# One-hots of the second edge pass made by VectorE instead of ScalarE in a two-layer graph network

**Profile.** The page is one execution under the profiler, slowest core; times in us unless marked ns, Lnnn a source line. Parts: engine busy times, 40 slices in busy tenths (PEclk is TensorE's granted clock), DMA queues, the critical chain, the costliest instruction groups (busy, mean ns, idle before and its releaser), DMA issues. The chain is left out here.

```text
span 3563.0 us, 49277 instructions
## 1 busy us (share of the span) xinstructions
PE 3359.1 (94%) x14664; PEld 2300.2 (65%) x14664; DVE 2323.5 (65%) x6000; ACT 1104.2 (31%) x2648; POOL 1989.9 (56%) x1984
## 2 busy tenths in 40 slices
PE   5999999999989899999999999998999999979998
PEld 4888888888844466666666643454554454459987
DVE  7332232322364698888888863789888888865655
ACT  3200000000000000000000002887999899843444
POOL 0677777777273566666666664765666666610000
PEclk9999999999987999999999998999999999989999
DMA  3333333333243455555555563997999899854553
GB/s 136 126 115 125 115 127 125 116 125 127 86 133 104 142 153 158 158 157 158 158 158 156 159 166 101 277 262 218 265 269 263 258 264 260 253 140 150 177 172 116
DMA packets 350225, 599.31 MB, mean 168 GB/s; under 512 B 62952, under 2 KB 196352, under 8 KB 349452
## 3 DMA queue, kind: packets, MB, share of 16 engines
q0 software_dynamic: 127536, 350.62, 35.2%
q1 hardware_dynamic: 221736, 244.85, 21.0%
q10 hardware_dynamic: 692, 0.68, 0.1%
HBM read 436.64 MB, written 159.29 MB: 167 GB/s over the span
## 5 line engine op out<-in xcount | busy, mean ns | idle before, releaser
L547 POOL DMA_INDIRECT region_k<-table,lists x1328 | 1341.2, 1010 | 862.6 <-PE ps L1462 699.9
L1462 PE MATMUL ps<-region_k,rings 128*128 128x512 f32 x2656 | 1445.2, 631 | 8.1 <-DMA region_k<-table,lists 4.8
L514 POOL DMA_INDIRECT sorted<-region_k,rings x625 | 626.3, 1002 | 283.1 <-issue 190.0
L1472 PEld LDWEIGHTS ps<-rings,region_k 128*128 128x128 f32 x2048 | 302.7, 192 | 446.1 <-issue 418.0
L1317 PE MATMUL ps<-w_hi,x_hi 128*128 128x512 f32 x1360 | 530.7, 390 | 34.1 <-DVE w_lo L761 34.1
L773 DVE TENSOR_TENSOR region_s<-ps,rings 128x512 f32<-128x512 f32 x280 | 193.6, 692 | 543.1 <-PE ps L1319 543.1
L1318 PE MATMUL ps<-w_lo,x_hi 128*128 128x512 f32 x1360 | 529.9, 390 | 0.0
L1319 PE MATMUL ps<-w_hi,x_lo 128*128 128x512 f32 x1360 | 529.8, 390 | 0.0
L1168 DVE TENSOR_TENSOR region_a<-ps,region_a 128x512 f32 x664 | 454.9, 685 | 110.9 <-PE ps L1462 101.0
L1462 PEld LDWEIGHTS ps<-region_k,rings 128*128 128x128 f32 x2656 | 417.9, 197 | 39.9 <-issue 33.6
L1152 DVE SCALAR_TENSOR_TENSOR rings<-rings,region_k,ps 128x128 f32<-128x128 f32 x1024 | 352.2, 344 | 117.8 <-DMA matrix<-rings 82.4
(11 more groups left out here) (287 smaller groups left out, 3674.6 us busy)
## 6 DMA issues: line engine op xcount, KB each, us to landing
table<-region_s SPq DMA_DIRECT2D x160, 512.0 KB, 2.8
matrix<-rings SPq DMA_DIRECT2D x1024, 64.0 KB
region_b<-matrix SPq DMA_DIRECT2D x80, 640.0 KB, 3.9
region_k<-table,lists POOLq DMA_INDIRECT x1328
sorted<-region_k,rings POOLq DMA_INDIRECT x625, 2.1
region_b<-in_wrelT_dram SPq DMA_DIRECT2D x8, 1024.0 KB
region_k<-in_wrelT_dram SPq DMA_DIRECT2D x8, 1024.0 KB
region_b<-in_xT_dram SPq DMA_DIRECT2D x1, 5000.0 KB, 14.7
```

Source lines behind the costliest of these rows:

```text
L514: pool.indirect_dma_start(sorted0[:, :], bass.IndirectOffsetOnAxis(ap=place_i[:, j:j + 1], axis=0), records[:, j, :], None).then_inc(s_put ...
L547: pool.indirect_dma_start(gathered[:, slot, :], None, tables[n][:, :], bass.IndirectOffsetOnAxis(ap=idx_of[n][:, c - n * CH:c - n * CH + 1 ...
L1462: nc.tensor.matmul(psum[pair % BANKS], hot, gathered[:, slot, :], start=(c % 2 == 0), stop=(c % 2 == 1)).then_inc(s_prod, 1)
L1472: nc.tensor.matmul(ps_inc(c, k), hotS[:, k % KRING, :], hotW[:, k % KRING, :], start=True, stop=True).then_inc(s_inc, 1)
```

**Timings so far.**

| what | value |
|---|---|
| time, median of 3 runs | 3562.73 us (3560.36 to 3570.93) |
| the profiled execution | 3564.83 us, span 3563.0 us |
| TensorE matmul, busy | 3359.1 us (94%) |
| VectorE, busy | 2323.5 us (65%) |
| ScalarE, busy | 1104.2 us (31%) |
| GpSimd, busy | 1989.9 us (56%) |
| mean granted TensorE clock | 0.974 |

**Reference program.**

```python
H_all = jnp.einsum('rod,nd->rno', W_rel, input) + b_rel[:, None, :]
msg_to_heads = H_all[rel, tails]
msg_to_tails = H_all[rel + R, heads]
agg = segment_sum(msg_to_heads, heads, N) + segment_sum(msg_to_tails, tails, N)
x = layernorm(x + relu(h_self + agg))
...
deg = segment_sum(w, dst, n)               # second layer, self-loops appended
norm = dinv[src] * w * dinv[dst]
out = segment_sum(h[src] * norm[:, None], dst, n)
```

**Modification.** In the second pass ScalarE no longer makes the lane one-hots: its function `hots`, which made four with an `Abs` activation each (through `equal`) and one `Relu` over all four, goes. VectorE's `hots`, one comparison over four chunks of lanes, now runs for the steps of both passes, at the same place of VectorE's loop as in the first. TensorE waits for the one semaphore in both passes. ScalarE keeps the one-hots of the block sources, and gets a wait on the products of the edges at every step of the second pass.

```diff
@@ scalar
-            def hots(step):
-                h = step - HALVES
-                if step == HALVES:
-                    act.wait_ge(s_lists[1], 1)
-                act.wait_ge(s_prod, (step - 1) * HALF)
-                equal(onehot[:, step % 2], lane1[:, h * HALF:(h + 1) * HALF], s_hot1)
...
             for step in range(HALVES - 1, 2 * HALVES):
-                if step + 1 < 2 * HALVES:
-                    hots(step + 1)
+                if step * HALF > CH:
+                    act.wait_ge(s_prod, step * HALF)
@@ vector
             for c in range(2 * CH):
-                if c % HALF == 0 and c // HALF + 1 < HALVES:
+                if c % HALF == 0 and c // HALF + 1 < 2 * HALVES:
                     hots(c // HALF + 1)
                 hot_blocks(c + EARLIER)
@@ tensor
                 if k == 0:
-                    if step < HALVES:
-                        pe.wait_ge(s_hot, step + 1)
-                    else:
-                        pe.wait_ge(s_hot1, step - HALVES + 1)
+                    pe.wait_ge(s_hot, step + 1)
```

More of the change, by code:

```diff
@@ L339, in build @@
         s_hotS = sem("s_hotS")
-        s_hot1 = sem("s_hot1")
         s_apart = sem("s_apart")
```

**Effect.** The edit cost 0.95% of the run time.

The changed kernel took 3599.17 us (median of 4 runs, 3595.2 to 3604.96) against 3566.06 us (3560.36 to 3570.93, 4 runs) of the kernel before: a ratio of 1.0095, 95% interval 1.0072 to 1.0118. It is 33 us slower. The profiled execution of the changed kernel took 3604.96 us, the longest of its four, with a span of 3603.1 us; that of before took 3564.83 us, with a span of 3563.0. So the two traces lie 40 us apart and the medians 33, and some 7 us of what the traces differ by can be chance.

What follows compares the result with a forecast made beforehand. The prediction took TensorE to wait for VectorE, not ScalarE, where edge chunks and block products run together. Four tenths of 94 us added VectorE work, 38 us, and nothing for the pass's start gave 3600 us, 8 in 10 between 3572 and 3640.

Steps and rivals of the forecast that it cites:

- It becomes slower, to 3600 us: Whole kernel: predicted 3600 us, 8 times in 10 between 3572 and 3640; slower had a chance of 0.80.
- The size of the added work: Where edge chunks and block products run together: 152 steps add about 94 us to VectorE, about 0.155 us a chunk.
- VectorE's idle time is nearly used up, over half of it waits for stores: Same stretch: VectorE's work goes from 1.24 to 1.40 us a chunk under a 1.44 us pace; idle time about 110 us.
- Four tenths of the added work come through: Same stretch: regular added work is absorbed better than a lumpy addition, so 38 of 94 us lengthen the kernel.
- The trial behind the three quarters: At 2400 to 2500 us, degree sums add 17.0 us to VectorE; nine chunks or 13 us less get done.
- Nothing for the start of the pass, and nobody waits for ScalarE: Second pass: its start, where VectorE has room, changes nothing; taking 176.4 us off ScalarE gives back almost nothing.
- The way to no loss: Same stretch: if stores pace the loop, their waits shrink by the comparisons' time; near 3560 us; within 0.3% had 0.13.

**Why the prediction was right, and which of its steps missed.**

The main cause of the slowdown: where edge chunks and block products run together, VectorE already set the pace, and the comparison gives it 90 us more to do (865.8 us busy, was 775.7). Half of that was absorbed by its waits for the stores of earlier block sums, which fell from 82.4 to 38.3 us; the stretch grew by 44.9 us in the traces, from 899.3 to 944.2. With the comparison alone added and ScalarE's work left in place the kernel lost 45 us, 1.0112 times the time before. With 14 buffers for the sums in place of 6, so that hardly any wait for a store was there to shrink, the change cost 80 us. The traces speak against two other causes: the granted clock of the stretch was 0.99 in both kernels, and TensorE's matmuls waited 1.2 us for gathered rows before the change and 2.3 us after it.

Point by point:

- **It becomes slower, to 3600 us.** Measured 3599.2 us. It was forecast 34 to 37 us above the kernel before, whose median was 3562.7 us then and 3566.1 us with one more run; it came 33 us above. That the total came within 1 us is in part luck: the four runs of the changed kernel spread over 10 us, and two terms of the sum are doubtful, as said below.
- **The size of the added work**, 0.69 us a comparison less 0.07 us of overlap, 94 us in all. Right: one takes 0.686 us in the stretch, and VectorE's busy time grew by 90.2 us, 0.59 us for each of 154. That is a net figure: beside the 105.7 us of the comparisons, the block one-hots took 320.3 us where they had taken 328.4. The Trainium skill, "VectorE: DVE Perf Modes", in its section on the trn2 errata of SBUF-source operations, gives an fp32 `tensor_tensor` add (N + 151) / 0.96 ns, 691 ns for 512 elements; the trace agrees, with a median of 691 ns for this comparison.
- **VectorE's idle time is nearly used up, over half of it waits for stores.** The share was right: of 123.6 us that it was not busy (110 had been put), 82.4 us were waits for stores, 9 us waits for TensorE, and nearly all the rest short gaps ahead of the sums. But it was not used up, 78.4 us of it stayed. Only the store waits gave way; what was left beside them stayed between 40 and 44 us in all six traced kernels: the two, the one with the comparison alone, the one with the comparison later in the loop, and the two with 14 buffers. So a work of 1.24 us a chunk under a pace of 1.44 us was not 0.2 us of slack: work, gaps and store waits together were the pace.
- **Four tenths of the added work come through.** This factor was a choice, put below the three quarters that came through of a burst of degree sums. In the traces it was 44.9 of 90.2 us, one half. But they lie 7 us further apart than the medians; if that surplus lay in the stretch, the share is 37.9 of 90.2 us, four tenths. The runs can't part the two. The trial behind the three quarters was not clean: in its window the granted clock was 0.91, against 1.00 in the windows around it and 0.99 over the whole stretch, so a part of the matmuls missing there may be the clock's, which the regular addition, at 0.99, didn't pay. Nor is the share a constant: with hardly any store waits left, 87.5 of 91.1 us came through.
- **Nothing for the start of the pass, and nobody waits for ScalarE.** This step failed, by some 3 us. At the start of the second pass TensorE waited for ScalarE's first one-hots, as their source view in the kernel before, 2000 to 2247 us, shows:

```profile
who waited for it (us, times):
  PEld ps L1462: 3.9, 1
  PE ps L1462: 3.1, 1
```

These rows are one wait, seen by the weight load and by the matmul behind it. In the timelines, the kernel before has a gap ahead of its second pass, and the changed kernel goes from the last chunk of the first pass into the second without one (start in us, duration in us, engine, line, operation):

```profile
2171.26 0.30 PEld L1462 LDWEIGHTS ps<-region_k,rings 128*128 128x128 f32 x2 [3.91 <-ACT rings L634]
2171.26 2.15 PE L1462 MATMUL ps<-region_k,rings 128*128 128x512 f32 x3 [3.09 <-ACT rings L634]
```

```profile
2164.27 7.97 PE L1451 MATMUL ps<-region_k,rings 128*128 128x512 f32 x18
```

The same gap of 3.1 us is in all three kernels with ScalarE's one-hots, and in none of the three with VectorE's. The block products began at 2246.9, 2249.2 and 2249.1 us in the former, and at 2240.3, 2245.7 and 2242.2 us in the latter, about 6 us earlier in the mean. The gap explains half of that. Most of the rest was there before the second pass began: the last chunk of the first started at 2167.1 us in the kernel before and 2164.3 in the changed one, and between 2163.6 and 2168.0 in the six, with no order by who makes the one-hots of the second pass.

In the traces, then, the stretch cost 44.9 us, the start gave back 6.6, and behind the stretch 1.8 us were lost: 40.1 us, where the forecast had 38 us for the stretch and nothing else. The stretch lost more than forecast and the start gave something back, which helped the total.

- **The way to no loss**, that the stores pace the loop and their waits shrink by all that the comparisons take. Half of it is what happened. Had the landing of stores been a fixed pace, more buffers would have changed nothing; they took 58 us off the kernel before.

The Trainium skill, "Perfetto Trace Analysis", section "Identifying the Most-Contended Engine", has one optimise the engine of highest occupancy first, and takes the occupancy of Vector, Scalar and GpSimd as it stands. In this stretch ScalarE had 784.7 us and VectorE 775.7 of 899.3, so of these three ScalarE stood highest, and by that rule taking work from it was right. Here the measurement decides: ScalarE's time went down by 275 us and VectorE's up by 90, and the stretch became longer. ScalarE waited 97.1 us for TensorE; VectorE waited 82.4 us for stores and 9.4 for TensorE, and what an engine waits for told the pacer where the shares, 87 and 86%, did not.

**What to carry to other kernels.**

To find the pacer of a loop, add up for each engine its busy time, the short gaps between dependent instructions, and its waits for buffers. The engine for which these make nearly the whole stretch, with hardly a wait for another engine, is the one to suspect, whatever its share of busy time says; here work laid on it was absorbed only by its waits for buffers. A run that adds the work alone, and one that takes the buffer waits away, test it. Before work is moved to such an engine, look whether its buffer waits can be removed: here eight more buffers were worth 58 us by themselves, more than the change cost with 6. And read the waits of the stretch ahead of the loop too, where a single wait of 3 us can hide.

**What the runs showed of the hardware.**

TensorE's busy time in the records is not a fixed amount of work. The same 3286 to 3289 matmul records, at the same granted clock of 0.99, were busy for 797 us in a stretch of 828 us, 824 in 899, 834 in 955 and 846 in 944. So 824 us was no floor by itself, and 92% busy did not say how near the stretch was to its end; the shortest one, 828 us, is still 4 us above 824.

Nor was a DMA share of 0.89 a limit: with 14 buffers in the kernel before, the DMA engines were 0.94 busy at 278 GB/s, against 0.89 at 256 GB/s with 6, and VectorE's waits for them fell from 82.4 to 14.3 us.
